# Preparation of a two-layer kernel taken super by super, down weights split in the loop, and a packed half tile in the shared expert

### Which function is being tuned?

```python
# x: (2048 tokens, 512); 32 sequences of 64 tokens, each with its own 64x64 matrix
# layer 0
xc = per_sequence_matrix(x, itok0, cond0)              # weights[conditions]
probs = softmax(xc @ W_r.T + b_r)                      # 8 experts, top 2
base1 = xc @ W1.T + b1                                 # 512 -> 2048
u1 = einsum('nd,erd->ner', xc, A1)                     # 8 experts x rank 8
for k in range(2):
    z1 = (u1 * onehot(idx_topk[:, k])[:, :, None]).reshape(N, 64)
    h = gelu(base1 + z1 @ B1_rf * 2)
    z2 = (einsum('nf,erf->ner', h, A2) * onehot(idx_topk[:, k])[:, :, None]).reshape(N, 64)
    res += w_topk[:, k:k+1] * (h @ W2.T + b2 + z2 @ B2_rf * 2)
x = x + res
# layer 1
xc = per_sequence_matrix(x, itok1, cond1) + bias
comb = top-2 softmax weights of xc @ gate_w            # 8 routed experts, H = 352
routed = sum_e comb[e] * (silu(xc @ w_gate[e]) * (xc @ w_up[e])) @ w_down[e]
shared = (silu(xc @ sw_gate) * (xc @ sw_up)) @ sw_down # 704 hidden
x = x + routed + shared
```

### What does the change do?

- Supers are prepared in the order 0, 1, 2, 3. Router and `u1` matmuls are one group of twelve with 80 output rows (before: 8 and 12). `xt` of supers 2 and 3 is built in the later half of the space of `w2_hi` and `w2_lo` and stored from there.
- Routing is done in two parts: super 0 alone (`route(0)`), then supers 1 to 3 together (`route(1)`). The masks of super 0 are made right after the first, the others between the second hidden tile of the loop and the first down product.
- `z_base` and `z_step` hold two supers. Super 0's are made in the preparation, the others inside the loop on VectorE, which also takes over the low part from GpSimd.
- Each tile of `w2` arrives with the tile of `w1` in one transfer, and is split in step f - 2 of the first super, high part on ScalarE and low part on VectorE.
- Two of the first super's block loads move from GpSimd's queue to ScalarE's.
- The shared expert's half tile is taken first in each super. Its 64 gate columns and 64 up columns are one stationary tile (12 matmuls in place of 24), and in the down product the high and low parts of its activations lie on the two halves of the partitions (2 matmuls in place of 3). Nothing is padded.

```diff
+            for n in range(2, NS):
+                sp.wait_ge(cond_done, 1 + (n - 1) * DC)
+                load_x(n)
+                load_bd(n)
+            load_w1(1)
+            for n in range(2, NS):
+                sp.wait_ge(xt_lo_done, 4 + (n + 1) * DC)
+                for half, dst in zip(xt_of(n), (xt_hi_d, xt_lo_d)):
+                    sp.dma_start(dst[n - 2], half.rearrange("p c n -> p (c n)").bitcast(F32)).then_inc(xt_st[n % 2], 16)
+                if n == 2:
+                    sp.wait_ge(wt_sb, 1)
+                    sp.dma_start(wrow_d[0:TPS, :], rho_t[0][:]).then_inc(wrow_st, 16)
+                    sp.wait_ge(wrow_st, 16)
+                    load_weights(0)
...
+                    if s == 0 and f == 2:
+                        sp.wait_ge(wt_sb, 2)
+                        sp.dma_start(wrow_d[TPS:J, :], rho_t[1][:]).then_inc(wrow_st, 16)
+                        sp.wait_ge(wrow_st, 32)
+                        load_weights(1)
...
-                if f == FT // NS:
-                    low_w1(0, 0)
-                    low_w1(1, 1)
-                pool.wait_ge(w2_hi_done, f + 1)
-                nc.gpsimd.tensor_tensor(w2_lo[:, f, :], w2_raw[:, f % (FT // 2), :], w2_hi[:, f, :].bitcast(F32),
-                                        ALU.subtract).then_inc(w2_lo_done, 1)
-
-            pool.wait_ge(w2_lo_done, FT)
-            for n in range(2 * NS):
-                z, cols = (z_base, z_step)[n % 2], slice(n // 2 * SUP, (n // 2 + 1) * SUP)
-                pool.wait_ge(z_hi, n + 1)
-                nc.gpsimd.tensor_tensor(z[ER:P, cols], zf[n % 2][ER:P, :], z[ER:P, cols].bitcast(F32), ALU.subtract)\
-                    .then_inc(z_ok, 1)
-            pool.wait_ge(z_ok, 2 * NS)
...
             def high_w2(f):
-                act.wait_ge(w2_in[f % (FT // 2)], 16 * (f // (FT // 2) + 1))
-                nc.scalar.copy(w2_hi[:, f, :], w2_raw[:, f % (FT // 2), :]).then_inc(w2_hi_done, 1)
+                act.wait_ge(w1_in[f % 2], 16 * (f // 2 + 1))
+                if f == KEEP:
+                    for u in range(2):
+                        act.wait_ge(xt_st[u], 32)
+                nc.scalar.copy(w2_hi[:, f, :], w_raw[f % 2][:, WT:WROW]).then_inc(w2_hi_done, 1)
...
+            high_x(0)
+            high_x(1)
+            logits_and_u1(0)
+            high_x(2)
+            exps(0, slice(0, TPS))
+            logits_and_u1(1)
+            high_x(3)
+            logits_and_u1(2)
+            rho_rows(0)
+            masks(0)
+            masks(1)
+            for f in range(2):
+                high_w2(f)
+                high_w1(f)
+            logits_and_u1(3)
+            exps(1, slice(TPS, J))
...
+                if f == 1:
+                    rho_rows(1)
+                    for n in range(2, 2 * NS):
+                        masks(n)
                 if f + 2 < FT:
+                    high_w2(f + 2)
...
+                    if shared_tile(q) < FULL:
+                        nc.scalar.activation(sh_s[:], ps_h[:, q % 2, :], ACT.Silu).then_inc(sil_done, 1)
+                    else:
+                        for k in range(2):
+                            nc.scalar.activation(sh_s[k * HALF:(k + 1) * HALF, :], ps_h[0:HALF, q % 2, :], ACT.Silu)
+                        nc.scalar.copy(sh_u[:], ps_h[HALF:P, q % 2, :]).then_inc(sil_done, 1)
...
+            def route(k, js):
+                softmax(rt, rc, lg[:], rb_rows[:], r_max, r_exp, js, k + 1)
+                for c in range(2):
+                    choose(rt, rc, c, w01[:, c, js], js)
+                link(nc.vector.reciprocal(rho[:, js], w01[:, 0, js]))
+                tt(rho[:, js], w01[:, 1, js], rho[:, js], ALU.mult).then_inc(w01_ok, 1)
+                tt(wsum[:, js], w01[:, 0, js], w01[:, 1, js], ALU.add)
+                link(tt(rt["l"][:, js], rt["oh1"][:, js], rt["oh0"][:, js], ALU.subtract))
+                for c, oh in ((0, rt["oh0"]), (1, rt["l"])):
+                    width = js.stop - js.start
+                    nc.vector.tensor_scalar((mexp_first, mexp_rest)[k][c][:].rearrange("p j (a e) -> p j a e", e=E),
+                                            oh[:, js].unsqueeze(2).to_broadcast([P, width, P // E, E]),
+                                            LORA_SCALE, None, ALU.mult).then_inc(mexp_ok, 1)
+
+            def place_z(n):
+
                 s, k = n // 2, n % 2
-                z, cols = (z_base, z_step)[k], slice(s * SUP, (s + 1) * SUP)
+                z, cols = (z_base, z_step)[k][:, s % 2, :], slice(s * SUP, (s + 1) * SUP)
                 dve.wait_ge(mt_read, n + 1)
-                if n == 0:
-                    dve.wait_ge(w2_lo_done, FT)
-                if n >= 2:
-                    dve.wait_ge(z_ok, n - 1)
-                link(tt(zf[n % 2][:], u1t[:, cols], (m_base, m_step)[k][:, cols], ALU.mult))
-                nc.vector.tensor_copy(z[:, cols], zf[n % 2][:]).then_inc(z_hi, 1)
+                dve.wait_ge(u1_twice, s + 1)
+                link(tt(zf[k][:], u1t[:, cols], (m_base, m_step)[k][:, cols], ALU.mult))
+                link(nc.vector.tensor_copy(z, zf[k][:]))
+                tt(z[ER:P], zf[k][ER:P, :], z[ER:P].bitcast(F32), ALU.subtract).then_inc(z_ok, 1)
+
+            def low_w2(f):
+                dve.wait_ge(w2_hi_done, f + 1)
+                tt(w2_lo[:, f, :], w_raw[f % 2][:, WT:WROW], w2_hi[:, f, :].bitcast(F32), ALU.subtract)\
+                    .then_inc(w2_lo_done, 1)
+
+            low_x(0)
+            low_x(1)
+            u1_rows(0)
+            low_x(2)
+            logits(0)
+            route(0, slice(0, TPS))
+            u1_rows(1)
+            logits(1)
+            low_x(3)
+            u1_rows(2)
+            logits(2)
+            place_z(0)
+            place_z(1)
+            u1_rows(3)
+            low_w2(0)
+            low_w2(1)
+            logits(3)
+            route(1, slice(TPS, J))
...
+                if s == 0:
+                    for f in range(FT):
+                        hidden_tile(f, v, f % 2)
+                        if f + 2 < FT:
+                            if f + 2 == KEEP:
+                                for u in range(2):
+                                    dve.wait_ge(xt_st[u], 32)
+                            low_w2(f + 2)
+                        if f in (5, 9):
+                            place_z(2 + f // 9)
+                else:
+                    hidden_tile(s * FT, v, 0)
                     add_sums(s - 1)
-                hidden_tile(s * FT + 1, v, 1)
-                with dve.Fori(1, FT // 2) as m:
-                    for u in range(2):
-                        hidden_tile(m * 2 + (s * FT + u), v, u)
+                    hidden_tile(s * FT + 1, v, 1)
+                    turns = ((1, 3), (3, 5), (5, FT // 2)) if s + 1 < NS else ((1, FT // 2),)
+                    for k, (a, b) in enumerate(turns):
+                        with dve.Fori(a, b) as m:
+                            for u in range(2):
+                                hidden_tile(m * 2 + (s * FT + u), v, u)
+                        if k < len(turns) - 1:
+                            place_z(2 * (s + 1) + k)
...
+            def cond_x(n, between=None):
+                u = n % 2
+                pe.wait_ge(bd_in[n][0], 16 * TPS)
+                if n == 0:
+                    pe.wait_ge(bd_in_act, 16 * (TPS // 2))
+                pe.wait_ge(bd_in[n][1], 16 * (TPS if n else TPS // 2))
+                pe.wait_ge(x_in_s[u], (n // 2 + 1) * 16)
                 for c in range(DC):
-                    pe.wait_ge(xt_lo_done, s * DC + c + 1)
+                    if c == 2 and between is not None:
+                        logit_rows(between)
+                    pe.wait_ge(xt_lo_done, n * DC + c + 1)
                     for j in range(TPS):
                         last = mm(ps_y[:, c, j * P:(j + 1) * P], x_in[u][:, j, c * P:(c + 1) * P],
-                                  bd[:, PREP[s] * TPS + j, :], start=True, stop=True)
+                                  bd[:, n * TPS + j, :], start=True, stop=True)
                     last.then_inc(cond_done, 1)
-                if s:
-
-                    logit_rows(s - 1)
-                pe.wait_ge(xt_lo_done, 4 + (s + 1) * DC)
-                pe.wait_ge(split_small, 6)
-                if s:
-                    pe.wait_ge(lgt_cp, s)
-                    pe.wait_ge(u1_read, s)
+
+            def router_and_u1(n):
+
+                o, (hi, lo) = ps_h[:, n % 2, :], xt_of(n)
+                pe.wait_ge(xt_lo_done, 4 + (n + 1) * DC)
+                if n == 0:
+                    pe.wait_ge(split_small, 5)
+                if n >= 2:
+                    pe.wait_ge(lgt_cp, n - 1)
+                    pe.wait_ge(u1_read, n - 1)
                 for c in range(DC):
-                    mm(ps_h[0:2 * E, 0, :], rw_hl[:, c].rearrange("p k e -> p (k e)"), xt_hi[u][:, c, :],
-                       start=(c == 0), stop=False)
```

(179 more changed lines are left out.)

260 lines of the change are left out of this document (108 added, 152 removed).

### What did one profiled run look like?

One profiled execution on the slowest core, in us unless ns is written; L12 is line 12 of the kernel. 1 busy time (PEld: TensorE's weight loads), 2 busy tenths in 40 slices (PEclk: granted clock), 3 DMA queues, 4 the chain that ended last, 5 costly groups with the idle time before them and its releaser, 6 DMA issues.

```text
span 1126.3 us, 15293 instructions
## 1 busy us (share of the span) xinstructions
PE 1047.7 (93%) x4995; PEld 858.1 (76%) x4996; DVE 529.2 (47%) x840; ACT 298.8 (27%) x522; POOL 405.4 (36%) x403
## 2 busy tenths in 40 slices
PE   7856999999999999999997999999989999999993
PEld 4635888788887888788865778777878988988992
DVE  2386666744555544645556433363344353442200
ACT  1541232111111111111122211120114444544451
POOL 3564324450000000000005100006437888988973
PEclk9977999999999999999998999999999999999997
DMA  7732543354424333443236210230144654666442
GB/s 254 263 101 90 178 154 104 112 165 151 140 96 149 124 134 137 160 136 112 94 109 216 93 38 1 74 116 2 40 161 131 156 128 89 155 157 149 78 64 38
DMA packets 55708, 136.52 MB, mean 121 GB/s; under 512 B 11000, under 2 KB 12376, under 8 KB 55160
## 3 DMA queue, kind: packets, MB, share of 16 engines
q1 hardware_dynamic: 38952, 107.53, 28.2%
q0 software_dynamic: 13408, 25.61, 11.5%
q10 hardware_dynamic: 3312, 2.91, 0.9%
HBM read 96.89 MB, written 39.14 MB: 121 GB/s over the span
## 4 chain that ended last, share of the span: by engine, by line
PE 71%; DMA 8%; DVE 7%; POOL 6%; issue 4%; SPq 2%; ACT 1%; PEldq 0%; POOLq 0%; DVEq 0%; PEld 0%; ACTq 0%
DMA out_x<-yt,slot_tok 7%; PE ps_y L1393 5%; PE ps_y L1394 5%; PE ps_y L1395 5%; PE ps_h L1357 5%; PE ps_h L1359 5%; PE ps_h L1358 5%; PE ps_u L1400 3%; PE ps_u L1401 3%; PE ps_y L1534 2%; PE ps_y L1536 2%; PE ps_h L1519 2%; PE ps_y L1535 2%; PE ps_h L1520 2%; PE ps_h L1521 2%
## 5 line engine op out<-in xcount | busy, mean ns | idle before, releaser
L1030 DVE TENSOR_TENSOR h<-h,wb 128x512 f32<-128x512 f32 x64 | 44.2, 691 | 203.3 <-ACT h L815 203.3
L1393 PE MATMUL ps_y<-w_hi,g_hi 128*128 (+1 forms) x256 | 102.8, 402 | 16.8 <-DVE g_lo L1038 10.2
L812 ACT ACTIVATE h<-ps_h,bias 128x512 f32<-128x512 f32 x64 | 44.0, 688 | 244.5 <-PE ps_h L1367 244.4
L1394 PE MATMUL ps_y<-w_lo,g_hi 128*128 (+1 forms) x256 | 102.3, 399 | 0.0
L1395 PE MATMUL ps_y<-w_hi,g_lo 128*128 (+1 forms) x256 | 101.8, 398 | 0.0
L1357 PE MATMUL ps_h<-xt_hi,w_hl 128*128 128x512 f32 x256 | 99.9, 390 | 0.5 <-issue 0.5
L1359 PE MATMUL ps_h<-xt_hi,w_hl 128*128 128x512 f32 x256 | 99.6, 389 | 0.0
L1358 PE MATMUL ps_h<-xt_lo,w_hl 128*128 128x512 f32 x256 | 99.6, 389 | 0.0
L683 POOL DMA_INDIRECT slot_d<-pay,pos_i x32 | 31.2, 976 | 142.9 <-DVE pay L1194 133.5
L1205 DVE CAST eg_hi<-e_raw 128x704 fp32r<-128x704 f32 x32 | 19.8, 678 | 127.3 <-PE ps_y L1622 116.2
L815 ACT ACTIVATE h<-ps_h,bias 128x512 f32<-128x512 f32 x64 | 44.0, 687 | 121.2 <-PE ps_h L1380 121.2
(11 more groups left out here) (273 smaller groups left out, 2587.7 us busy)
## 6 DMA issues: line engine op xcount, KB each, us to landing
w_hl<-w1s_d SPq DMA_DIRECT2D x49, 704.0 KB, 4.1
w1s_d<-w_hl SPq DMA_DIRECT2D x16, 704.0 KB, 4.7
e_raw<-in_wgu SPq DMA_DIRECT2D x8, 1408.0 KB, 7.6
w_raw<-in_w1b SPq DMA_DIRECT2D x16, 352.0 KB, 3.4
x_in<-in_x SPq DMA_DIRECT2D x4, 1024.0 KB, 7.5
xres<-in_x SPq DMA_DIRECT2D x16, 256.0 KB, 4.4
x_d<-xres SPq DMA_DIRECT2D x4, 1024.0 KB, 7.7
acc<-x_d SPq DMA_DIRECT2D x4, 1024.0 KB, 7.9
```

The lines of the kernel that those rows point to most:

```text
L812: nc.scalar.activation(h0[u][:], ps_h[:, u, :], ACT.Gelu_apprx_tanh, bias=b).then_inc(h0_done, 1)
L1030: tt(h1[u][:], h1[u][:], wb[:, v, :], ALU.mult).then_inc(gch, 1)
L1393: mm(ps_y[:, j, :], g_hi[u][:, cols], sl(w2_hi), start=first, **kw)
L1394: mm(ps_y[:, j, :], g_hi[u][:, cols], sl(w2_lo), start=False, **kw)
```

### How long did it take before?

| | us |
|---|---|
| time, median of 3 (lowest to highest) | 1127.71 (1124.82 to 1130.48) |
| the profiled execution's own time | 1127.91 |
| its span | 1126.3 |
| PE busy in the span | 1047.7 (93%) |
| DVE busy | 529.2 (47%) |
| ACT busy | 298.8 (27%) |
| POOL busy | 405.4 (36%) |
| mean granted TensorE clock | 0.976 of full |

### Did it help?

Run time went down by 3.5%.

| | before | after |
|---|---|---|
| time, median of 4 (lowest to highest), us | 1128.27 (1124.82 to 1130.48) | 1087.62 (1086.23 to 1091.60) |
| profiled execution, span, us | 1126.3 | 1086.2 |
| PE busy, us | 1047.7 | 1022.3 |
| DVE busy, us | 529.2 | 534.8 |
| POOL busy, us | 405.4 | 372.4 |

The ratio is 0.9648, with a 95% interval of 0.9613 to 0.9684. The forecast was 1103 us with a range of 1094 to 1113. The mean granted clock rose mostly because the stretch at the lower level in the preparation, in which TensorE waits, got shorter: the kernel before has 0.79 and 0.52 from 60 to 100 us, the kernel after 0.55 from 60 to 70 us and 0.94 from 70 to 80, and both have 1.00 from 100 us to 180.

What follows compares the result with a forecast made beforehand. The prediction took VectorE's path to bound the preparation, while TensorE waits, and TensorE to bound the shared expert. From 1127.7 us it took 15 (preparation), added 1 (loop) and took 10.5 (shared expert): 1103 us, range 1094 to 1113.

Steps and rivals of the forecast that it cites:

- Eight low-rank values leave the path, 15 us: Preparation, VectorE: eight low-rank values from 74.45 to 89.52 us leave the path, two made earlier, six in the loop.
- The second routing (the top-2 choice for the last 12 token tiles) takes the old 12 us and 3 us of masks: Preparation, ahead of the first hidden tile: about the old 12 us from logits to masks, then some 3 us of masks.
- The last routing starts at about 58 us: Preparation: last logits at about 58 us, as the first routing eats up earlier block loads and missing w2 copies.
- The loop loses about 1 us: Loop, VectorE busy 13.24 of 20 us: 1 us of loss allowed for the low-rank values placed there.
- The prediction's step of 7.9 us: Loop: a step lasts about 7.9 us, so one more split of roughly 0.9 us fits.
- 17 of the 64 removed matmuls of the shared expert turn into waiting for the slot table (which token stands in which row of the routed tiles), so 10.5 us stay: Shared expert: 64 matmuls, 14 us, fall away; 17 of them, 3.7 us, mostly become waiting; about 10.5 us stay.
- 5 of first tile: End of the preparation: from the masks to the first down product it takes the old 5 us.
- its 15 us of gain: Preparation: the first down product starts near 79 us in place of 94.39, 15 us gained.

### Why was the prediction wrong?

The main cause of the gain is that VectorE's queue ahead of the first hidden tile became shorter. The first down product came at 67.0 in place of 94.4 us, and 27.4 of the 40.1 us lie there. With six extra low-rank values placed on VectorE ahead of the loop of the new kernel, the span grew by 12.9 us again; the stretch that holds them took 11.2 us more.

- *Eight low-rank values leave the path, 15 us:* right. The trace has 15.1 us for them, and six extra ones cost 12.7 us of VectorE's time in the new kernel. What the prediction did not see is that 6.6 of the 15.1 us were casts held up by GpSimd (1.37 in place of 0.43 us, seven times).
- *The second routing (the top-2 choice for the last 12 token tiles) takes the old 12 us and 3 us of masks:* this step failed and is the largest error, 6.4 us. Both together took 8.65 us. The old 12 us were read as the cost of the routing, but they held 4.2 us in which GpSimd's splitting of `w2` stretched five of VectorE's operations from 0.29 to as much as 1.27 us. The change takes that work away from GpSimd's queue at this time. With GpSimd nearly idle in the old kernel, shapes untouched, the masks began 4.15 us sooner after the start of the routing and the kernel took 1122.2 us in place of 1126.2 (2.8 to 6.9 us less by the interval); with GpSimd made busy in the new kernel the same stretch grew by 4.0 us and the kernel took 1092.6 us. The rest of the 6.4 us comes from shorter rows (0.26 in place of 0.29 us for each of some 25 operations, 0.8 us) and from two mask operations in place of sixteen (about 1.4 us), both read from the traces. The Trainium skill, "SBUF — State Buffer", section "Who interferes with whom", says that a VectorE instruction with two SBUF inputs contends with a GpSimd instruction that reads SBUF, and that a reduction does not. The trace of the old kernel agrees: in the routing the stretched ones are all two-input operations, and a reduction among them took 0.29 us. One two-input operation, at 64.27 us, took only 0.32 us; the GpSimd instruction beside it had 0.16 us left when it began.
- *The last routing starts at about 58 us:* mis-sized by some 4 us, it was 54.03. This one is not fully settled. The old kernel and two variants whose preparation begins with the same loads start it at 59.43, 59.26 and 56.53 us, the new one and its two variants at 54.03, 56.29 and 55.23. The means are 58.4 and 55.2, so about 3 us seem to come with the change, and up to 3 us are a scatter between these single profiles. In the old kernel's family it goes with TensorE's wait for the block loads, 3.6, 4.0 and 1.2 us. Which part of the new load order brings the 3 us was not tested.
- *The loop loses about 1 us:* right in kind; it lost 0.6 us. VectorE's load rose from some 13.3 to 16.4 of 20 us in the first super, and the new splits fell into its waits for the GELUs: 35.7 of 100 us before (100 to 200 us), 22.0 after (72 to 172 us). The prediction's step of 7.9 us was read a little long; 63 steps took 484.5 us, 7.7 each.
- *17 of the 64 removed matmuls of the shared expert turn into waiting for the slot table (which token stands in which row of the routed tiles), so 10.5 us stay:* this step failed by 2.8 us; 13.3 us stayed. With the half tile alone in the old kernel the part behind layer 0 fell by 13.0 us, and the wait stayed at 1.0 us. From the count of tokens to the end of that wait it takes 66.9 us in the old kernel and 63.2 in the new one: the 3.7 us that the prediction wrote off were gained. The wait was misread: it is not for the table. VectorE converts the table right behind its addition of the first down tile of the last super, in program order. The read of the table is issued at 807.8 us and the conversion starts at 817.17 before, 772.2 and 777.75 after. The 9.4 us between them, in which the transfer has to land, shrank to 5.5 us and were still enough. The 64 matmuls are worth 14.5 us (0.227 us each in the last super); 2.3 us were given back as a new wait. In the first super the short first tile ends before the store of the preceding super's rows has landed, which VectorE needs before it writes the next ones; with the half tile alone this wait was 2.6 us. Some 1.4 us more came from the passage into layer 1 (26.8 to 25.4 us, also with the half tile alone), where the old kernel cleared padding and split wider rows; which of these brings it was not isolated.

In sum: 1103 less 6.4 (routing), about 4 (its start), 0.7 (first tile, 4.3 us in place of 5), 0.4 (loop) and 2.8 (shared expert) is 1088.7; measured was 1087.6. The prediction's own terms for the first down product (start at 58, 12 of routing, 3 of masks, 5 of first tile) add to 78 us, and its 15 us of gain mean 79.4; this rounding makes up the rest.

These views of VectorE, before and after, show the conversion in its place, right behind the addition:

```profile
816.57 0.69 DVE L1263 TENSOR_TENSOR acc<-ps_y,acc 128x512 f32<-128x512 f32 x1 [1.51 <-PE ps_y L1536]
817.17 0.21 DVE L1270 CAST slot_f<-slot_tab 40x128 f32<-40x128 int32 x1
```

```profile
777.14 0.69 DVE L1331 TENSOR_TENSOR acc<-ps_y,acc 128x512 f32<-128x512 f32 x1 [1.29 <-PE ps_y L1636]
777.75 0.21 DVE L1338 CAST slot_f<-slot_tab 40x128 f32<-40x128 int32 x1
```

And the wait for the rows in the kernel after, timelines, the wait in brackets: VectorE waits for the store (DMA), TensorE for VectorE.

```profile
590.14 1.41 DVE L1173 TENSOR_SCALAR xc<-ps_u,side_col 128x512 f32<-128x512 f32 x2 [2.35 <-DMA xc_d<-xc]
```

```profile
591.04 1.95 PE L1579 MATMUL ps_u<-acc,bdq 128*128 128x512 f32 x4 [2.32 <-DVE xc L1173]
```

### What carries over to other kernels?

Before an old duration is carried over into a new schedule, look at what the neighbouring engine did at that time: one line with one shape and two durations in the same trace (1.24 and 0.29 us here) says that the longer one is not the operation's own. A wait at a join has to be followed to the instruction in front of the releaser; where that is only program order behind a product of the waiting engine itself, the wait does not grow as long as the chain beside it has time to spare. And work that leaves a serial prologue is worth its full length, if the loop's engine has gaps for it: 15.1 us against 0.6 us.

### What did the runs show of the hardware?

VectorE's two-input operations are held up by GpSimd's subtractions. Taking GpSimd's work away and giving it extra work both show it: 0.29 us alone and 0.92 to 1.27 us beside GpSimd in the kernel before, 0.26 against 0.74 to 1.08 us in the kernel after with GpSimd made busy. Even an operation of 12 elements a partition took 1.13 us (0.17 alone); it ended 0.03 us after GpSimd's 1.58 us instruction. In the routing a stretched operation ends 0.1 to 0.2 us after the GpSimd instruction that it met, so what it loses is what that instruction has left, whatever its own size. The casts of the low-rank values were held up too (1.37 us against 0.43), though they read one tile.

It goes the other way as well, and some of it is left in the new kernel: GpSimd's 128x64 subtraction took 1.03 us beside VectorE's wide mask operations, 0.32 us at 45.03 us, and the first operation on `h`, ahead of the first down product, took 2.02 us in place of 0.69.

```profile
60.91 1.03 POOL L611 TENSOR_TENSOR w_hl<-w_raw,w_hl 128x64 fp32r<-128x64 f32 x1 [11.65 <-ACT w_hl L770]
61.91 2.25 POOL L613 TENSOR_TENSOR w_hl<-w_raw,w_hl 128x640 fp32r<-128x640 f32 x1
```

```profile
62.68 2.02 DVE L1076 TENSOR_TENSOR h<-h,wb 128x512 f32<-128x512 f32 x1
```

Two profiles whose instructions up to the first down product are the same reached it 3 us apart (95.4 and 92.5 us for the first product with `g_lo`).
